# One layer with two mixtures of experts and an attention between them: the first mixture's eight experts combined on VectorE, in a new order of the work

## The chip, the cores and the metric

The program runs on one core of one Trainium2 chip. The core has five engines that work side by side, each through its own list of instructions in order: TensorE (PE, matrix products into PSUM), VectorE (DVE), ScalarE (ACT), GpSimd (POOL) and SyncE (SP, which here issues the DMAs). They wait for one another on semaphores. The metric is the device time of one execution in microseconds (us); of several runs the median counts.

## The reference, cut to what matters

Eight sequences of 512 tokens with 128 channels go through feed-forward, attention and feed-forward, each with a layer norm ahead and a residual behind. A feed-forward sends each token to one of eight experts; an expert takes 512 tokens of all 4096, in order, and those that come later get nothing.

```python
x = x + 0.5 * ffn(layernorm(x), wg, W, b)
x = x + attn(layernorm(x), w_qkv, w_out, b_out)
x = x + 0.5 * ffn(layernorm(x), wg, W, b)

def ffn(x, wg, W, b):                      # tokens xt, T = 4096, E = 8, C = 512
    probs = softmax(xt @ wg)
    mask = one_hot(argmax(probs), E)
    locations = cumsum(mask, axis=0) - mask
    mask = mask * (locations < C)
    gate = sum(probs * mask, axis=-1)
    # dispatch, each expert's product with W[e] plus b[e], and back, weighted by gate

def attn(x, w_qkv, w_out, b_out):          # 16 heads of 8 channels, 8 blocks of 64 queries
    # local: softmax over keys in a window of 64 around each query, within the sequence
    # global: softmax over every 64th key; the two results are added
    return (local + global_) @ w_out + b_out
```

## The kernel before, in words

The work on one sequence is cut into stages named by letters: `x` loads it, `p` norms it for the first feed-forward, `g` gates, `a` is the first feed-forward, `b` the front of the attention (queries, keys, values, and a bound on each query's logits), `c` its back (softmax, weighted sums, projection), `d` the norm ahead of the second feed-forward, `e` and `f` the two halves of that one. A round `i` runs each stage on another sequence (`a` on sequence i, `b` on i-1, `c` and `d` on i-2, `e` on i-3, `f` on i-4), so that 14 rounds, from -2 to 11, do all eight sequences. In rounds 4 to 7 all of `a` to `f` are at work; these are called whole rounds here. Rounds 0 to 3 fill the pipeline, rounds 8 to 11 drain it. Within a round the order on each engine is the one in which its `body` calls the parts; nothing sorts it at run time. The tables in `USES` say in which order the PSUM banks `T`, `Y0`, `Y1`, `O`, `S0` and `S1` are handed from use to use, and the semaphores count by it.

The parts that matter here:

- **Experts** (`experts`, L623 to L625): for each of the four tiles of 128 tokens, three products fill bank `Y0` with the results of experts 0 to 3, and three more fill `Y1` with 4 to 7. A bank is filled again when its reader is done.
- **Combining, stage a.** DVE reads `Y0`: two running sums, `acc` and `odd`, each result times its gate (L1153, L1156), and then their sum (L1165). ACT reads `Y1`: four scaled copies (`scale_experts`, L876). POOL adds these up and adds DVE's sum to them (L486, L489, L492), which gives `x1`. Four tiles to a sequence.
- **Combining, stages e and f.** For sequences 0 to 4 ACT scales all eight results (eight L876 to a tile) and POOL adds them up (L502 to L517). For the last three DVE takes half (`combine_half`).
- **The gate** (`gate`, L579; `route` L1090 and L1092; ACT's exponential `gate_exp` L901; `choose`; `locations` L590; `keep`, up to L1130) ends in the gates `gm`, which PE turns (`gates_turned`, L602) and multiplies with the experts' biases (`bias`, L611) into bank `T`; DVE's `residual` (L1139) starts the sums from there.
- **Query and key parts.** DVE's `lower_parts` (L1189, L1191, L1193) gives the lower halves of queries and keys; SP then writes both to DRAM and gathers them into `qx` and `ks` (`stack`, L373 to L385). Only then can PE form the key logits of stage `b` (`logits`, L689, eight blocks, in `S0` and `S1` by turns), of each of which DVE takes the maxima (`block_max`, L1227).
- **The bound** (`query_max`, L1233, two halves): SP carries the maxima to a row of `qx` (`place_max`, L396, L400). The logits of stage `c` of the next round wait for them, block 0 for the first half, block 4 for the second.
- **Norms.** `statistics` on DVE (L1048 to L1056), POOL's power (`rsqrt`, L472), then `layernorm` on DVE (L1078).

## Time and profile before

| | us |
|---|---|
| median of 3 runs | 427.28 (426.43 to 427.83) |
| the profiled execution | 430.66 |
| its span, first to last instruction | 428.9 |
| busy: PE, DVE, ACT, POOL | 354.5, 326.4, 248.9, 176.2 |

The profile is of one execution. "Busy" is the time in which an engine had an instruction under way; an engine in the middle of its list that is not busy waits for a semaphore. Neither PE (83% of the span) nor DVE (76%) is busy throughout, since the first and the last rounds are thin: in 40 equal slices, DVE stands at nine tenths or more in several of the middle ones, and so does PE. The mean granted clock of PE was 0.938 of full speed. The HBM traffic was 61 GB/s over the span.

### The profile page before, as it was taken

How to read it: one execution, taken by the hardware profiler on the slowest of the kernel's cores; microseconds unless marked ns; L12 is line 12 of the kernel's file. 1: busy time of each engine (PE TensorE's matmuls, PEld its weight loads, DVE VectorE, ACT ScalarE, POOL GpSimd, SP SyncE). 2: the span in 40 equal slices, each digit the busy share in tenths (PEclk: the TensorE clock that was granted, in tenths of full speed). 3: DMA queues.
4: the chain of work that ended last, by engine and by line, in shares of the span. 5: the costliest groups of instructions: out<-in, count | busy, mean ns of one | idle time of the engine just before them, and what ended most of it. 6: DMA issues, size and time to landing. Idle time of an engine off the chain costs nothing.

```text
span 428.9 us, 11659 instructions
## 1 busy us (share of the span) xinstructions
PE 354.5 (83%) x4419; PEld 241.4 (56%) x4419; DVE 326.4 (76%) x969; ACT 248.9 (58%) x600; POOL 176.2 (41%) x255
## 2 busy tenths in 40 slices
PE   0393685989798999899989998999999989799673
PEld 0222434856675576557755775576757676656420
DVE  6555679588947996999699969895889589845563
ACT  0332531765465749675976587668767786257233
POOL 4534034015210664367345825481547252213225
PEclk9996876899979999999999999999899999889979
DMA  5800393060024000610061006000520060000000
GB/s 170 180 29 0 119 226 73 20 173 28 4 82 134 4 3 6 188 50 3 5 190 50 3 6 189 27 3 3 161 57 3 5 190 26 5 2 28 0 26 26
DMA packets 26780, 26.76 MB, mean 62 GB/s; under 512 B 3940, under 2 KB 22436, under 8 KB 26724
## 3 DMA queue, kind: packets, MB, share of 16 engines
q1 hardware_dynamic: 26724, 26.01, 22.1%
q8 instruction: 36, 0.59, 0.6%
q14 instruction: 20, 0.16, 0.1%
HBM read 17.09 MB, written 8.91 MB: 61 GB/s over the span
## 4 chain that ended last, share of the span: by engine, by line
PE 47%; DVE 20%; ACT 19%; issue 5%; DMA 5%; POOL 1%; SPq 1%; ACTq 0%; POOLq 0%; DVEq 0%
PE bank_S L689 8%; ACT scaled L876 7%; PE bank_Y L623 5%; PE bank_T L611 4%; PE bank_Y L625 4%; PE bank_Y L624 4%; PE bank_O L708 4%; PE bank_T L579 4%; DVE rmax L1227 4%; ACT pr L891 3%; PE bank_T L650 2%; ACT xt L860 2%; ACT q L915 2%; PE bank_T L569 2%; PE bank_Y L641 2%
## 5 line engine op out<-in xcount | busy, mean ns | idle before, releaser
L876 ACT ACTIVATE scaled<-bank_Y,gms 128x128 f32<-128x128 f32 x336 | 94.2, 395 | 54.7 <-PE bank_Y L625 54.7
L689 PE MATMUL bank_S<-qx,ks 114*128 114x128 f16 (+1 forms) x1024 | 79.3, 227 | 8.5 <-DVE rmax L1227 3.8
L1227 DVE TRANSPOSE_TENSOR_REDUCE rmax<-bank_S 128x32 f32<-128x1024 f32 x64 | 79.2, 1241 | 1.6 <-PE bank_S L689 0.7
L689 PEld LDWEIGHTS bank_S<-qx,ks 114*128 114x128 f16 (+1 forms) x1024 | 67.0, 102 | 22.0 <-DVE rmax L1227 4.7
L891 ACT ACTIVATE pr<-bank_S 128x1024 f32<-128x1024 f32 x64 | 66.0, 1033 | 19.1 <-PE bank_S L689 17.9
L486 POOL TENSOR_TENSOR twos<-scaled 128x256 f32<-128x256 f32 x32 | 23.9, 746 | 84.8 <-ACT scaled L876 84.8
L472 POOL TENSOR_TENSOR rstd<-ve,mhalf 128x4 f32<-128x4 f32 x24 | 24.4, 1015 | 79.4 <-DVE ve L1056 79.4
L623 PE MATMUL bank_Y<-we_hi,xt_lo 128*128 128x512 f16 x128 | 51.7, 404 | 5.8 <-DVE odd L1156 2.1
L624 PE MATMUL bank_Y<-we_hi,xt_hi 128*128 128x512 f16 x128 | 51.5, 402 | 0.0
L625 PE MATMUL bank_Y<-we_lo,xt_hi 128*128 128x512 f16 x128 | 51.2, 400 | 0.0
L502 POOL TENSOR_TENSOR fours<-scaled 128x512 f32<-128x512 f32 x20 | 26.1, 1305 | 37.1 <-ACT scaled L876 37.1
L708 PE MATMUL bank_O<-pr,va 128*9 128x64 f32 x2048 | 40.6, 221 | 0.0
L708 PEld LDWEIGHTS bank_O<-pr,va 128*9 128x9 f32 x2048 | 29.4, 91 | 16.8 <-issue 14.4
L623 PEld LDWEIGHTS bank_Y<-we_hi,xt_lo 128*128 128x128 f16 x128 | 12.9, 101 | 39.0 <-issue 22.6
L569 PE MATMUL bank_T<-cst,xn 128*128 128x128 f32 x96 | 19.3, 315 | 18.8 <-DVE onesb L1042 10.1
L1078 DVE TENSOR_SCALAR xn<-x,mv,rstd 128x128 f32<-128x128 f32 x96 | 26.1, 342 | 10.4 <-POOL rstd L472 10.4
L1156 DVE SCALAR_TENSOR_TENSOR acc<-bank_Y,gms,acc 128x128 f32<-128x128 f32 x64 | 21.7, 340 | 8.6 <-PE bank_Y L625 7.9
L569 PEld LDWEIGHTS bank_T<-cst,xn 128*128 128x128 f32 x96 | 12.7, 152 | 24.2 <-DVE onesb L1042 10.1
L860 ACT ACTIVATE bt<-bank_Y 128x128 f32<-128x128 f32 x32 | 8.8, 274 | 27.0 <-PE bank_Y L727 27.0
L499 POOL TENSOR_TENSOR twos<-scaled 128x256 f32<-128x256 f32 x12 | 8.8, 729 | 36.5 <-ACT scaled L876 36.5
L1090 DVE TENSOR_REDUCE lmax<-bank_T 128x4 f32<-128x32 f32 (+1 forms) x11 | 2.3, 207 | 27.5 <-PE bank_T L579 27.5
L1048 DVE BATCH_NORM_STATS2 st<-x 128x6 f32<-128x128 f32 x96 | 20.5, 276 | 3.5 <-POOL x L492 2.0
(117 smaller groups left out, 715.4 us busy)
## 6 DMA issues: line engine op xcount, KB each, us to landing
ks<-k_parts SPq DMA_DIRECT2D x16, 384.0 KB, 5.2
k_parts<-k SPq DMA_DIRECT2D x8, 432.0 KB, 2.7
q_parts<-q SPq DMA_DIRECT2D x8, 384.0 KB, 2.4
qx<-q_parts SPq DMA_DIRECT2D x16, 192.0 KB
x<-in_x SPq DMA_DIRECT2D x8, 256.0 KB, 3.0
out<-y SPq DMA_DIRECT2D x8, 256.0 KB, 2.4
ks<-in_k_rows SPq DMA_DIRECT2D x2, 768.0 KB
qx<-in_q_rows SPq DMA_DIRECT2D x2, 768.0 KB
```

Source lines behind the costliest of these rows:

```text
L472: nc.gpsimd.tensor_tensor(rstd[f][:, :], ve[f][:, :], mhalf[:, :], ALU.pow).then_inc(sems[f"rstd_ready{f}"], 1)
L502: nc.gpsimd.tensor_tensor(fours[:, :, :], scaled[1][:, t % 2, 0:4, :], scaled[1][:, t % 2, 4:8, :], ALU.add)\
L569: last = nc.tensor.transpose(T[:, t * P:(t + 1) * P], xn[f][:, t, :], ident)
L623: nc.tensor.matmul(out, lo, we_hi[:, cols], start=True, stop=False, skip_group_check=True)
L624: nc.tensor.matmul(out, hi, we_hi[:, cols], start=False, stop=False, skip_group_check=True)
L625: nc.tensor.matmul(out, hi, we_lo[:, cols], start=False, stop=True, skip_group_check=True).then_inc(full[f"Y{n}"], 1)
L689: last = nc.tensor.matmul(bank[s][:, c * P:(c + 1) * P], ks[pb][0:rows, c, n % 2, (n // 2) * P:(n // 2 + 1) * P], qx[pb][0:rows, c, :, n * ...
L708: last = nc.tensor.matmul(O[32 * c:32 * c + VW, j * P + (n % 2) * W:j * P + (n % 2 + 1) * W], va[pb][:, n, h, :], pr[n % 2][:, h, :], star ...
L876: last = nc.scalar.activation(scaled[f][:, t % 2, slot, :], bank[n][:, (e - first) * P:(e - first + 1) * P], ACT.Copy, scale=gms[:, t, f, ...
L891: nc.scalar.activation(pr[n % 2][:, :, :].rearrange("p h w -> p (h w)"), bank[s][:, :], ACT.Exp).then_inc(read[s], 1)
L1078: nc.vector.tensor_scalar(xn[f][:, t, :], src[:, t, :], mv[f][:, t, 0:1], rstd[f][:, t:t + 1], ALU.subtract, ALU.mult)\
L1227: nc.vector.tensor_reduce(rmax[:, n // 4, :, n % 4, :], bank[s][:, :].rearrange("p (h v q) -> p h v q", v=2, q=32), AX.X, ALU.max, apply_t ...
```

## The change

In stage `a`, DVE now takes all eight results: after the four of `Y0` it goes on with the four of `Y1` into the same two running sums, and its last addition writes `x1` itself. ACT no longer scales for stage `a`, and POOL no longer adds for it (its `combine` is gone). So a tile takes nine instructions of DVE where it took five, and no longer four of ACT and three of POOL. A bank `Y1` of stage `a` is now released by DVE. Stages `e` and `f` combine as before. The order of the calls on PE, ACT, DVE and POOL is another one throughout, and `USES` goes with it.

```diff
 USES = {
-    "Y0": "b_q f_exp2 b_v0 f_exp3 a_exp0 a_exp1 a_exp2 a_exp3 e_exp0 e_exp1 c_wo0 c_wo1 c_wo2 c_wo3".split(),
+    "Y0": "b_q f_exp2 f_exp3 b_v0 e_exp0 a_exp0 a_exp1 a_exp2 e_exp1 a_exp3 c_wo0 c_wo1 c_wo2 c_wo3".split(),
...
-            def combine(r, t):
-
-                pool.wait_ge(read["Y1"], r.emptied("Y1", f"a_exp{t}"))
-                nc.gpsimd.tensor_tensor(twos[0][:, :, :], scaled[0][:, t % 2, 0:2, :], scaled[0][:, t % 2, 2:4, :], ALU.add)\
-                    .then_inc(pool_steps["a"], 1)
...
             def combine(r, t):
 
-
+                if t == 0 and r.ran("a", 2):
+                    dve.wait_ge(sems["x1b_ready"], r.last("x1b_ready", "a", 2))
+                    dve.wait_ge(sems["xn_ready1"], r.last("xn_ready1", "a", 2))
                 dve.wait_ge(read["T"], r.emptied("T", "a_bias"))
                 dve.wait_ge(full["Y0"], r.filled("Y0", f"a_exp{t}"))
                 marks = {}
-                for e in range(E // 2):
-                    src = Y0[:, e * P:(e + 1) * P]
-                    if e >= 2:
+                for e in range(E):
+                    src = (Y0 if e < E // 2 else Y1)[:, e % (E // 2) * P:(e % (E // 2) + 1) * P]
+                    if e == E // 2:
+                        dve.wait_ge(full["Y1"], r.filled("Y1", f"a_exp{t}"))
+                    if e == E // 2 + 1:
+                        dve.wait_ge(read["Y0"], r.emptied("Y0", f"a_exp{t}"))
+                    elif e >= 2:
                         dve.wait_ge(steps["a"], r.step("a", marks[e - 2]))
...
-                dve.wait_ge(steps["a"], r.step("a", marks[2]))
-                dve.wait_ge(read["Y0"], r.emptied("Y0", f"a_exp{t}"))
-                nc.vector.tensor_tensor(acc[0][:, t, :], acc[0][:, t, :], odd[0][:, t, :], ALU.add).then_inc(sems["first_four_ready"], 1)
+                dve.wait_ge(steps["a"], r.step("a", marks[E - 2]))
+                dve.wait_ge(read["Y1"], r.emptied("Y1", f"a_exp{t}"))
+                nc.vector.tensor_tensor(x1[r.buf("a")][:, t, :], acc[0][:, t, :], odd[0][:, t, :], ALU.add).then_inc(sems["x1_ready"], 1)
```

In the order of a round, four places matter. On DVE, `lower_parts` now stands ahead of `route` instead of behind it, and the maxima 0 to 3 stand ahead of all four tiles of stage `a`, where they stood between them; three tiles then follow in a row, and the fourth comes behind maxima 4 and 5. On PE, the key logits 0 to 2 stand ahead of stage `a`'s bias and experts, and the weighted sums 0 and 1 of stage `c` ahead of the queries' product. On ACT, the scalings of the second feed-forward's third tile and one exponential of stage `c` stand ahead of `gate_exp`; and `upper_tokens` of stage `e` (L896) stands ahead of the exponentials 4 and 5, where it stood behind them. On POOL, the power for stage `p` moved from the head of a round to behind `add_bias`.

PE in round 1, from the last counting product of the gate (`hotb`) on; `S0` and `S1` take key logits, `T` the turned gates and then the bias, `Y0` and `Y1` the first tile's experts. Before:

```order
L594 MATMUL bank_T<-hotb,onesb 128x16 x4
L602 MATMUL bank_T<-cst,gm_all 128x128
L611 MATMUL bank_T<-bexp_s,gmt 128x512
L623 MATMUL bank_Y0<-we_hi,xt_lo0 128x512
L624 MATMUL bank_Y0<-we_hi,xt_hi0 128x512
L625 MATMUL bank_Y0<-we_lo,xt_hi0 128x512
L623 MATMUL bank_Y1<-we_hi,xt_lo0 128x512
L624 MATMUL bank_Y1<-we_hi,xt_hi0 128x512
L625 MATMUL bank_Y1<-we_lo,xt_hi0 128x512
L689 MATMUL bank_S0<-qx0,ks0 128x128 x8
```

And now, in the same place:

```order
L578 MATMUL bank_T<-hotb,onesb 128x16 x4
L673 MATMUL bank_S0<-qx0,ks0 128x128 x8
L586 MATMUL bank_T<-cst,gm_all 128x128
L673 MATMUL bank_S1<-qx0,ks0 128x128 x8
L673 MATMUL bank_S0<-qx0,ks0 128x128 x8
L595 MATMUL bank_T<-bexp_s,gmt 128x512
L673 MATMUL bank_S1<-qx0,ks0 128x128 x8
L607 MATMUL bank_Y0<-we_hi,xt_lo0 128x512
L608 MATMUL bank_Y0<-we_hi,xt_hi0 128x512
```

Four blocks of key logits moved ahead of the first tile's experts, and the first of them ahead of the turned gates.

DVE in a whole round, one tile of stage `a` with its neighbours (`rmax` are key maxima). Before:

```order
L1139 TENSOR_TENSOR acc0<-bank_T,x0_1 128x512
L1156 SCALAR_TENSOR_TENSOR acc0<-bank_Y0,gms,acc0 128x128
L1153 TENSOR_SCALAR odd0<-bank_Y0,gms 128x128
L1156 SCALAR_TENSOR_TENSOR acc0<-bank_Y0,gms,acc0 128x128
L1156 SCALAR_TENSOR_TENSOR odd0<-bank_Y0,gms,odd0 128x128
L1165 TENSOR_TENSOR acc0<-acc0,odd0 128x128
L1227 TENSOR_REDUCE rmax<-bank_S0 128x16x2
```

And now, the fourth tile with the maxima ahead of it:

```order
L1215 TENSOR_REDUCE rmax<-bank_S1 128x16x2
L1230 RECIPROCAL rl1<-bank_T 128x16
L1232 TENSOR_TENSOR ol1<-bank_T,rl1 128x128
L1142 SCALAR_TENSOR_TENSOR acc0<-bank_Y0,gms,acc0 128x128
L1139 TENSOR_SCALAR odd0<-bank_Y0,gms 128x128
L1142 SCALAR_TENSOR_TENSOR acc0<-bank_Y0,gms,acc0 128x128
L1142 SCALAR_TENSOR_TENSOR odd0<-bank_Y0,gms,odd0 128x128
L1142 SCALAR_TENSOR_TENSOR acc0<-bank_Y1,gms,acc0 128x128
L1142 SCALAR_TENSOR_TENSOR odd0<-bank_Y1,gms,odd0 128x128
L1142 SCALAR_TENSOR_TENSOR acc0<-bank_Y1,gms,acc0 128x128
L1142 SCALAR_TENSOR_TENSOR odd0<-bank_Y1,gms,odd0 128x128
L1153 TENSOR_TENSOR x1_0<-acc0,odd0 128x128
```

The tile is longer by the four steps on `Y1`, and its last row writes `x1`.

## Rows read from the trace of the kernel before

**Rows 1.** Windows, one per round: length, busy PE, PEld, DVE, ACT, POOL, clock
```profile
38.00:76.10 38.10, 27.12 (x154) 16.55 (x155) 28.03 (x80) 12.39 (x30) 9.79 (x15) 0.72 0.49 118
76.10:113.60 37.50, 33.13 (x511) 25.12 (x509) 30.48 (x92) 22.75 (x46) 9.81 (x15) 0.96 0.23 64
113.60:158.80 45.20, 41.57 (x539) 30.25 (x537) 35.44 (x109) 28.02 (x64) 16.69 (x24) 0.92 0.18 53
203.00:247.00 44.00, 40.72 (x551) 28.44 (x550) 38.17 (x109) 31.87 (x80) 23.25 (x32) 1.00 0.21 60
```

**Rows 2.** Waits of DVE in the whole round from 203 to 247 us
```profile
DVE lmax L1090 <- PE bank_T L579: 1.9, 1, 1.9
DVE xn L1078 <- POOL rstd L472: 1.0, 1, 1.0
DVE acc L1156 <- PE bank_Y L625: 0.5, 2, 0.3
DVE vge L1219 <- PE bank_T L666: 0.5, 2, 0.2
DVE gms L1128 <- ACT scaled L876: 0.4, 1, 0.4
```

**Rows 3.** The chain of waits, its shares by line, of the page
```profile
PE bank_S L689 8%; ACT scaled L876 7%; PE bank_Y L623 5%; PE bank_T L611 4%; PE bank_Y L625 4%; PE bank_Y L624 4%; PE bank_O L708 4%; PE bank_T L579 4%; DVE rmax L1227 4%; ACT pr L891 3%; PE bank_T L650 2%; ACT xt L860 2%; ACT q L915 2%; PE bank_T L569 2%; PE bank_Y L641 2%
```

**Rows 4.** Timeline of DVE: a key maximum and one tile of the first feed-forward
```profile
188.01 1.24 DVE L1227 TRANSPOSE_TENSOR_REDUCE rmax<-bank_S 128x32 f32<-128x1024 f32 x1
189.18 0.31 DVE L1156 SCALAR_TENSOR_TENSOR acc<-bank_Y,gms,acc 128x128 f32<-128x128 f32 x1
...
189.92 0.34 DVE L1156 SCALAR_TENSOR_TENSOR odd<-bank_Y,gms,odd 128x128 f32<-128x128 f32 x1
190.36 0.29 DVE L1165 TENSOR_TENSOR acc<-acc,odd 128x128 f32<-128x128 f32 x1
190.57 0.68 DVE L1139 TENSOR_TENSOR acc<-bank_T,x 128x512 f32<-128x512 f32 x1
```

**Rows 5.** Timeline of DVE: operations with POOL at work (213, 220) and without (83)
```profile
83.73 0.68 DVE L1189 TENSOR_TENSOR q<-qf,q 128x512 f16<-128x512 f32 x1
...
213.05 1.51 DVE L1189 TENSOR_TENSOR q<-qf,q 128x512 f16<-128x512 f32 x1
214.49 1.21 DVE L1191 TENSOR_TENSOR k<-kf,k 128x512 f16<-128x512 f32 x1
...
220.41 0.23 DVE L1128 SCALAR_TENSOR_TENSOR gms<-top,prob 128x64 f32<-128x64 f32 x1 [0.40 <-ACT scaled L876]
220.55 1.30 DVE L1130 SCALAR_TENSOR_TENSOR gm_all<-top,prob 128x64 f32<-128x64 f32 x1
```

**Rows 6.** Timeline of ACT and PE at the gate of a whole round
```profile
210.50 2.17 ACT L876 ACTIVATE scaled<-bank_Y,gms 128x128 f32<-128x128 f32 x8
...
210.66 1.95 PE L579 MATMUL bank_T<-wg_s,xt 128*128 128x8 f32 x16
```

**Rows 7.** Timeline of DVE, PE: from query parts and maxima to the logits
```profile
46.45 0.69 DVE L1189 TENSOR_TENSOR q<-qf,q 128x512 f16<-128x512 f32 x1 [0.36 <-ACT q L915]
...
94.55 0.62 PE L689 MATMUL bank_S<-qx,ks 112*128 112x128 f16 x8 [0.58 <-DMA ks<-k_parts]
...
108.77 0.28 DVE L1233 TENSOR_REDUCE nmax<-bank_O 128x32 f16<-128x128 f32 x1
...
114.02 0.62 PE L689 MATMUL bank_S<-qx,ks 114*128 114x128 f16 x8 [0.28 <-DMA qx<-max_parts]
```

**Rows 8.** Timeline of DVE in the first round
```profile
16.66 1.77 DVE L1111 CAST hotb<-hot 128x32 bf16<-128x32 f32 x1
...
35.30 0.87 DVE L1048 BATCH_NORM_STATS2 st<-x 128x6 f32<-128x128 f32 x4 [1.99 <-POOL x L492]
```

**Rows 9.** Timeline of PE and DVE in round 9
```profile
372.64 1.89 PE L689 MATMUL bank_S<-qx,ks 114*128 114x128 f16 x16 [1.67 <-DMA qx<-max_parts]
...
389.85 0.69 DVE L1084 TENSOR_TENSOR xt_lo<-xt,xt_hi 128x512 f16<-128x512 f32 x1 [2.85 <-ACT xt_hi L896]
```

More of the change, by code:

```diff
@@ L163, in build @@
         odd = [sb(f"odd{f}", [P, TILES, P]) for f in range(2)]
-        scaled = [sb(f"scaled{f}", [P, 2, (1 + f) * E // 2, P]) for f in range(2)]
+        scaled = sb("scaled", [P, 2, E, P])
         fours = sb("fours", [P, 4, P])
-        twos = [sb(f"twos{f}", [P, 2, P]) for f in range(2)]
-        ones = [sb(f"ones{f}", [P, P]) for f in range(2)]
+        twos = sb("twos", [P, 2, P])
+        ones = sb("ones", [P, P])
         nt = sb("nt", [P, KEYS])
@@ L740, in body @@
                     logits(r, "c", 0)
+                    logits(r, "c", 1)
                 if b:
@@ L772, in body @@
                 if c:
-                    weigh(r, 2)
-                    weighed_turned(r, 0)
                     weigh(r, 3)
                     logits(r, "c", 5)
+                if b:
+                    logits(r, "b", 0)
                 if g:
                     gates_turned(r)
-                if c:
-                    out_turned(r, 0)
+                if b:
+                    logits(r, "b", 1)
+                if e:
+                    bias(r, 1, "e")
+                if b:
+                    logits(r, "b", 2)
@@ L781, in body @@
+                if e:
+                    experts(r, 1, "e", 0)
                 if a:
                     bias(r, 0, "a")
+                if b:
+                    logits(r, "b", 3)
+                if c:
+                    weigh(r, 4)
+                if a:
                     experts(r, 0, "a", 0)
                 if b:
-                    logits(r, "b", 0)
-                if e:
-                    bias(r, 1, "e")
+                    logits(r, "b", 4)
                 if a:
                     experts(r, 0, "a", 1)
-                if c:
-                    weigh(r, 4)
@@ L792, in body @@
                 if b:
-                    logits(r, "b", 1)
+                    logits(r, "b", 5)
                 if a:
                     experts(r, 0, "a", 2)
+                if b:
+                    global_turned(r)
+                if c:
+                    weigh(r, 5)
+                if e:
+                    experts(r, 1, "e", 1)
+                if b:
+                    maxima_turned(r, 0)
+                if c:
+                    weighed_turned(r, 1)
+                if a:
+                    experts(r, 0, "a", 3)
@@ L875, in scale_experts @@
                         slot = e - E // 2 if halved else e
-                        last = nc.scalar.activation(scaled[f][:, t % 2, slot, :], bank[n][:, (e - first) * P:(e - first + 1) * P], ACT.Copy,
+                        last = nc.scalar.activation(scaled[:, t % 2, slot, :], bank[n][:, (e - first) * P:(e - first + 1) * P], ACT.Copy,
                                                     scale=gms[:, t, f, e:e + 1])
@@ L954, in body @@
                     exp(r, 0)
+                    exp(r, 1)
                 if b:
@@ L1159, in combine @@
                         ins.then_inc(read["Y0"], 1)
+                    elif e == E - 1:
+                        ins.then_inc(read["Y1"], 1)
                     else:
@@ L1277, in body @@
                 p, g, a, b, c, d, e, f = (s in r.stages for s in "pgabcdef")
+                if c:
+                    normalise(r, 0)
+                if f and r.halved("f"):
+                    combine_half(r, "f", 2)
                 if p:
                     statistics_x(r)
[L1280 to L1283 removed]
                 if b:
@@ L1286, in body @@
                 if g:
+                    route(r)
                     choose(r)
@@ L1320, in body @@
                     block_max(r, 2)
+                if a:
+                    residual(r, 0, "a", x0[r.buf("a")])
+                if b:
+                    block_max(r, 3)
+                if a:
+                    combine(r, 0)
                 if e and r.halved("e"):
                     combine_half(r, "e", 0)
+                if a:
+                    combine(r, 1)
+                    combine(r, 2)
+                if b:
+                    block_max(r, 4)
+                    block_max(r, 5)
                 if c:
                     normalise(r, 1)
+                if a:
+                    combine(r, 3)
                 if b:
-                    block_max(r, 3)
+                    query_max(r, 0)
                 if a:
```

211 lines of the change are left out of this document (78 added, 133 removed).

## The prediction, made before the result was known

> **What bounds the kernel now.** I read the page's slices first: PE and DVE are both at nine tenths in the middle, and neither is anywhere else. So I cut the span where each round's first norm of stage `a` starts [rows 1]. A whole round lasts 44.0 us, with PE busy for 40.7, DVE for 38.2, ACT for 31.9 and POOL for 23.3; rounds 1 and 2 last 38.1 and 37.5 and leave DVE idle for 10 and 7. The reader should see two engines near the limit in a whole round and two with room. The change gives time to the two with room and takes it from DVE. The waits of DVE in a whole round come next [rows 2]: 4.3 us in all, of which 1.9 are for the gate's product and 1.0 for POOL's power. What is left, 44.0 - 4.3 = 39.7 us, is DVE's own sequence, including gaps between steps. Last the chain of waits [rows 3]: it runs through PE, DVE and ACT in turn, with 7% on ACT's scalings of all three stages. So no one engine sets the round; PE and DVE do by handing banks back and forth.
>
> **The change, part by part.**
>
> *Four more steps to a tile.* In a tile the first step starts at 189.18 and the fourth at 189.92, so a step takes 0.25 us of DVE, though it is busy for 0.34 [rows 4]. Sixteen steps to a round are +4.0 us on DVE. The final addition stays (it only writes elsewhere). In eight rounds that is 32 us of DVE, against nothing on the path from what leaves ACT and POOL, except where DVE waits for them. ACT loses sixteen scalings to a round (eight take 2.17 us [rows 6], so some 4.3), POOL twelve sums; both were idle beside DVE and PE [rows 1], so I count nothing for them by themselves.
>
> Here a rule speaks against the change. The eight scalings of ACT take 2.17 us, 0.27 each [rows 6], and a DVE step 0.25 [rows 4]: reading PSUM costs the two the same here. The Trainium skill, Perfetto Trace Analysis, section Optimizing Scalar/DVE Operations, gives DVE about 125 ns of access overhead on PSUM and ScalarE about 51. By that a step would cost DVE 0.07 more than ACT, an estimate of +1.2 us to a round beside the sum; the rows deny it.
>
> *DVE and POOL.* At 213 and 220 us, with POOL adding, the query part takes 1.51 us, the key part 1.21 and the gates' product 1.30; the first takes 0.68 at 83 us with POOL still, and the gates' twin of the same size 0.23 [rows 5]. That is 0.83 + 0.53 + 1.07 = 2.4 us of stall to a whole round. In the new order the two parts come before the second feed-forward's scalings are done, and the gates later than its sums, so all three find POOL still: -2.4. In exchange `xt_lo` of stage `a` falls among the sums of tile 3: +0.65, the stall of the query part scaled down a little. The steps of `combine` read one operand from PSUM; row 189.92 is as long as the others while POOL was at work, so they pay nothing.
>
> The rule behind this is in the Trainium skill, SBUF — State Buffer, section Who interferes with whom: an instruction of VectorE with two SBUF inputs waits for GpSimd to finish its reading one. The trace agrees by those stalls. By it alone the sum would be the same.
>
> *New waits of DVE in a whole round.* Laid end to end in the new order: the gate's product starts 0.16 us after the scalings of the second feed-forward [rows 6], now with an exponential of stage `c` between these and the gate's own. It reads as many columns as eight scalings, in one instruction, so I take half of their 2.17: about 1.0. That comes out 0.75 us after `route` is done. The gate's product itself is late by 0.7, since the query parts no longer stand behind `route`. The global logits come 0.4 late, `xt_hi` of stage `a` 0.55, the bias 0.3. Together 2.7, where the waits of before other than the power came to 3.3; the power's 1.0 stays. Bounds for the new ones: 0.5 (what the bias and the banks need at least) to 5 (twice my value, since each wait is passed on to PE).
>
> So a whole round: 39.7 + 4.0 - 2.4 + 0.65 + 2.7 + 1.0 = 45.65, and about 0.3 less for small operations that POOL stalled too: 45.3, which is +1.3 us. PE, busy for 40.7 [rows 1], has the room. Four whole rounds: +5.2. Round 3 has no `f`, so its scalings and sums aren't in the way: 44.8 for 45.2, -0.4.
>
> *Round 0.* A cast of 32 columns takes 1.77 us, as POOL clears buffers at the time, and DVE later waits 1.99 for POOL's last sum of the first feed-forward [rows 8]. POOL no longer waits for the second power before it clears, so the clearing is over before the cast: -1.4, the cast keeping some 0.4. The last wait of 1.99 goes, and four more steps and the addition come, 1.4: -0.6. Together -2.0, bounds -3.5 and 0. The power itself comes after stage `a`'s now, and takes its microsecond beside the first norm.
>
> *Rounds 1 and 2.* Here lies most of the loss. From the query part's start to the first key logits the gather takes 10.8 us (83.73 to 94.55, the latter a wait for the DMA [rows 5, 7]). Before, the biases, the first tile and DVE's first combining ran in that time. Now PE has key logits 0 to 2 ahead of the bias, and the turned gates behind logits 0; DVE has maxima 0 to 3 ahead of every tile. So nothing of stage `a` runs in the shadow, and all of it behind it. Round 1: the query part starts at 46.45 - 2.0 = 44.45 [rows 7], logits 0 at 55.3, the first maximum 0.66 later. From there DVE needs eight maxima at 1.17 (188.01 to 189.18), the residual 0.7, four tiles at 1.39 + 1.0, and 2.0 for statistics and small parts, an estimate: 21.6 us [rows 4]. It is done at 77.6, and the norm that stood at 76.1 is 1.5 late. Round 2: its first logits wait for the first maxima's way through DRAM, 5.25 us (108.77 to 114.02 [rows 7]); these maxima are now taken behind the fourth tile, at 73.5, so the logits start at 78.8, 2.7 behind the cut of 76.1. With the two weighted sums ahead of the queries' product (0.6, an estimate) the query part starts at 83.7 + 3.3 = 87.0, logits 0 at 97.8, maxima at 98.5; DVE's work from there is the 21.6 and 2.2 for stage `c`'s parts, an estimate from the round's 30.5 busy, so 122.3 against 113.6: the loss has grown to +8.7. Bounds: +4 if the gather lands earlier or a block overlaps, +12 if PE, left still for five microseconds, comes back at the lower clock, as it stood at 0.72 in round 1 [rows 1].
>
> *The drain.* In round 9 PE waits 1.67 us for maxima, and DVE 2.85 for `xt_hi` behind two exponentials [rows 9]. The first maxima of round 8 now come sooner, ahead of a tile's half-combining: the 1.67 goes, and some 0.6 before it, -2.3. `xt_hi` moved ahead of both exponentials, and 2.0 of the 2.85 go with them. Together -4.3, bounds -6 and 0.
>
> **The sum.** +8.7 - 0.4 + 5.2 - 4.3 = +9.2 us on the profiled execution, whose 430.66 (1.76 around its span) would be 439.9. That execution is 3.4 above the median of 427.28, and I carry the difference over: 436.5.
>
> **Rivals.** *DVE closes up.* With the stalls gone and no new wait but the power and half a microsecond, a round is 39.7 + 4.0 - 2.4 + 1.0 + 0.5 - 0.3 = 42.5. For it: ACT and POOL have room to be early everywhere; against it: the gate's path still goes through ACT's scalings of `f`. Then round 3 gives -2.7, four whole rounds -6.0, the drain -4.3, with the same +8.7: 423.0, faster. It decides from a whole round under 43.0.
>
> *Whole rounds stay at 44.0.* PE's waits for ACT's releases fall as DVE's rise, the round being a handing back and forth: 8.7 - 0.4 - 4.3 = +4.0, 431.3. For it: PE's room of 4 us; against it: DVE's 41 us of work with the power's wait leave under 3 for all others.
>
> *PE's clock falls in whole rounds.* In 113.6 to 158.8 the clock stood at 0.92 with PE's round longer by a microsecond [rows 1]. If waits for DVE bring that into each of five rounds, at 1.5 to 2 us: 445. For it: PE now waits for banks before nearly every tile; against: each such wait is under half a microsecond.
>
> **How the numbers follow.** Chances: the forecast 0.60, DVE closing up 0.15, rounds unchanged 0.13, the clock 0.12. 0.3% is 1.3 us, about what a measurement can tell from no change. Faster: 0.15 and 0.02 of the rest; within: 0.07, from the lower ends of the forecast and of unchanged rounds (a ramp at +4 and the drain in full give 427); slower 0.76. The forecast's own range is 430 to 443 (the ramp's and the drain's bounds, not all at once); the 8-in-10 range takes in most of the clock's case and the lower end, 425 to 446.
>
> **What would show it.** The windows of the whole rounds at 45 us, with DVE busy for 40 or more. Query and key parts at 0.7 us, the gates' product at 0.3. In rounds 1 and 2 a DVE idle for some three to five microseconds ahead of the first key maximum, and PE waiting for `ks`, with all four tiles behind. Round 0's cast at 0.2. In round 9 no wait for `xt_hi`. The prediction is wrong if whole rounds end under 44 us, or if the key logits of rounds 1 and 2 don't wait.

## The result: slower by 4.7%, and the profile after

The kernel after takes 446.75 us (median of 4 runs, 445.5 to 449.0) against 426.86 for before on the same chip: ratio 1.047, 95% interval 1.0436 to 1.0504. The forecast was 436.5, range 425 to 446. The sign and the whole rounds came as forecast, the size did not. Ratios and intervals, here and below, leave out executions that lie over 1.5% above the fastest of their kernel. The profiled execution takes 445.5 us, its span 443.7 (before: 430.66 and 428.9), so the two traces differ by 14.8 us and the medians by 19.9.

The windows of after, cut at the same events as [rows 1] (length; busy PE, PEld, DVE, ACT, POOL; granted clock; DMA share; GB/s), rounds 1, 2, 3 and a whole round:

```profile
35.70:79.00 43.30, 27.75 (x151) 17.81 (x151) 32.22 (x95) 7.82 (x14) 3.15 (x3) 0.74 0.43 103
79.00:125.60 46.60, 39.56 (x510) 28.78 (x510) 34.71 (x108) 18.58 (x30) 4.38 (x5) 0.84 0.17 52
125.60:170.90 45.30, 40.36 (x539) 28.85 (x538) 39.05 (x125) 23.97 (x48) 10.09 (x12) 0.96 0.19 53
216.40:261.60 45.20, 41.54 (x551) 28.46 (x550) 40.01 (x125) 27.88 (x64) 16.22 (x20) 1.00 0.20 59
```

The whole round has grown by 1.2 us and its VectorE has 1.8 us more to do; ACT and POOL have 4.0 and 7.0 us less, and the round is longer all the same. Round 2 has grown by 9.1, at a granted clock of 0.84 where before had 0.96. VectorE's waits in that whole round (in all, times, longest), which answer [rows 2]:

```profile
DVE xn L1058 <- POOL rstd L471: 1.2, 1, 1.2
DVE lmax L1070 <- PE bank_T L563: 1.0, 1, 1.0
DVE lsum L1078 <- ACT lexp L887: 0.6, 1, 0.6
DVE acc L1119 <- PE bank_T L595: 0.3, 1, 0.3
DVE xt_lo L1064 <- ACT xt_hi L882: 0.2, 1, 0.2
DVE lgm L1191 <- PE bank_T L634: 0.2, 1, 0.2
DVE rl L1230 <- PE bank_T L701: 0.2, 1, 0.2
```

The operations that POOL had stalled in [rows 5], in VectorE's timeline of after, and the one that now falls among POOL's sums (`xt_lo`):

```profile
224.79 0.69 DVE L1177 TENSOR_TENSOR q<-qf,q 128x512 f16<-128x512 f32 x1
225.39 0.69 DVE L1179 TENSOR_TENSOR k<-kf,k 128x512 f16<-128x512 f32 x1
...
232.03 1.24 DVE L1064 TENSOR_TENSOR xt_lo<-xt,xt_hi 128x512 f16<-128x512 f32 x1 [0.23 <-ACT xt_hi L882]
...
235.90 0.22 DVE L1110 SCALAR_TENSOR_TENSOR gm_all<-top,prob 128x64 f32<-128x64 f32 x1
```

The parts take 0.69 for 1.51 and 1.21, the gates 0.22 for 1.30, `xt_lo` 1.24 for 0.69. The Trainium skill, SBUF — State Buffer, section Who interferes with whom, has an instruction of VectorE with two SBUF inputs contend with one of GpSimd that reads SBUF; the trace agrees in both directions. Last the shares of the chain by line, for [rows 3]:

```profile
DVE acc L1142 9%; DVE rmax L1215 7%; DMA ks<-k_parts 7%; PE bank_S L673 6%; PE bank_T L595 4%; DVE odd L1142 4%; ACT scaled L862 4%; PE bank_Y L616 4%; PE bank_O L692 3%; DMA q_parts<-q 3%; ACT pr L877 3%; PE bank_Y L607 2%; DVE st L1028 2%; PE bank_T L553 2%; PE bank_Y L609 2%
```

VectorE's steps and maxima now lead, and the gather of the keys (`ks<-k_parts`), absent from [rows 3], stands third.

### The profile page after: what moved, and what is told of

Its sections match the earlier page's. It is cut to its first block, busy times and chain, and to the rows that moved or that the text cites. A ratio compares the mean times of both kernels' runs of the same rounds, so it can differ in the third digit from the quotient of the medians.

```text
span 443.7 us, 11539 instructions
## 1 busy us (share of the span) xinstructions
PE 359.9 (81%) x4419; PEld 242.1 (55%) x4419; DVE 348.7 (79%) x1097; ACT 215.1 (48%) x472; POOL 122.1 (28%) x159
## 4 chain that ended last, share of the span: by engine, by line
DVE 35%; PE 31%; DMA 11%; ACT 10%; issue 8%; SPq 3%; POOL 1%; DVEq 0%; POOLq 0%; ACTq 0%
DVE acc L1142 9%; DVE rmax L1215 7%; DMA ks<-k_parts 7%; PE bank_S L673 6%; PE bank_T L595 4%; DVE odd L1142 4%; ACT scaled L862 4%; PE bank_Y L616 4%; PE bank_O L692 3%; DMA q_parts<-q 3%; ACT pr L877 3%; PE bank_Y L607 2%; DVE st L1028 2%; PE bank_T L553 2%; PE bank_Y L609 2%
## 5 line engine op out<-in xcount | busy, mean ns | idle before, releaser
L673 PE MATMUL bank_S<-qx,ks 114*128 114x128 f16 (+1 forms) x1024 | 77.4, 225 | 9.2 <-DMA ks<-k_parts 6.5
L877 ACT ACTIVATE pr<-bank_S 128x1024 f32<-128x1024 f32 x64 | 65.1, 1044 | 37.9 <-PE bank_S L673 37.9
L673 PEld LDWEIGHTS bank_S<-qx,ks 114*128 114x128 f16 (+1 forms) x1024 | 65.2, 101 | 30.6 <-issue 10.0
L862 ACT ACTIVATE scaled<-bank_Y,gms 128x128 f32<-128x128 f32 x208 | 57.7, 401 | 22.9 <-PE bank_Y L609 22.3
L607 PE MATMUL bank_Y<-we_hi,xt_lo 128*128 128x512 f16 x128 | 51.3, 401 | 11.4 <-DVE odd L1142 5.8
L1142 DVE SCALAR_TENSOR_TENSOR acc<-bank_Y,gms,acc 128x128 f32<-128x128 f32 x128 | 43.9, 343 | 3.4 <-PE bank_Y L609 2.2
L607 PEld LDWEIGHTS bank_Y<-we_hi,xt_lo 128*128 128x128 f16 x128 | 13.2, 103 | 43.7 <-issue 18.9
L846 ACT ACTIVATE pgt<-bank_T 128x512 f32<-128x512 f32 x8 | 4.8, 597 | 62.8 <-PE bank_T L643 62.8
L1142 DVE SCALAR_TENSOR_TENSOR odd<-bank_Y,gms,odd 128x128 f32<-128x128 f32 x96 | 32.8, 342 | 0.0
L553 PE MATMUL bank_T<-cst,xn 128*128 128x128 f32 x96 | 17.3, 306 | 18.3 <-DVE onesb L1022 10.1
L930 ACT ACTIVATE osb<-bank_O 128x512 f32<-128x512 f32 x32 | 19.1, 595 | 14.0 <-PE bank_O L692 13.6
L595 PE MATMUL bank_T<-bexp_s,gmt 64*128 64x512 f32 x32 | 21.6, 761 | 2.1 <-ACT gmt L846 2.1
L709 PE MATMUL bank_Y<-pgt,vge 128*128 128x128 f32 x64 | 14.7, 312 | 9.6 <-DVE odd L1142 5.3
```

Of the source, the lines that this page charges most:

```text
L553: last = nc.tensor.transpose(T[:, t * P:(t + 1) * P], xn[f][:, t, :], ident)
L595: nc.tensor.matmul(T[:, :], gmt[:, :], bexp_s[:, f, :, :].rearrange("r t c -> r (t c)"), start=True, stop=True, skip_group_check=True).the ...
L607: nc.tensor.matmul(out, lo, we_hi[:, cols], start=True, stop=False, skip_group_check=True)
L673: last = nc.tensor.matmul(bank[s][:, c * P:(c + 1) * P], ks[pb][0:rows, c, n % 2, (n // 2) * P:(n // 2 + 1) * P], qx[pb][0:rows, c, :, n * ...
L862: last = nc.scalar.activation(scaled[:, t % 2, slot, :], bank[n][:, (e - first) * P:(e - first + 1) * P], ACT.Copy, scale=gms[:, t, f, e:e ...
L877: nc.scalar.activation(pr[n % 2][:, :, :].rearrange("p h w -> p (h w)"), bank[s][:, :], ACT.Exp).then_inc(read[s], 1)
```

## Experiments

Lengths of rounds in us, from VectorE's timelines: round 0 ends at the first norm of stage `a`'s result; round 1 runs from there to the masked global values (`vge`), the others from `vge` to `vge`; the rest runs to the end of the span. A row stands for one execution, the last column for the median of several. In the text, brackets behind a time hold its ratio to before on the same chip and that ratio's 95% interval; on the chips used, before took 426.4 to 427.8 us.

| kernel (profiled execution) | round 0 | 1 | 2 | 3 | mean of 4-7 | rest | median us |
|---|---|---|---|---|---|---|---|
| before | 38.0 | 37.9 | 37.5 | 45.1 | 44.05 | 94.1 | 426.9 |
| before, again | 37.3 | 39.4 | 37.6 | 45.4 | 44.0 | 92.9 | 430.6 (one) |
| after | 35.7 | 43.1 | 46.6 | 45.2 | 45.35 | 91.6 | 446.75 |
| after, again | 35.7 | 42.2 | 48.8 | 46.2 | 45.4 | 91.7 | 446.8 (of two) |
| e1 combining alone | 36.8 | 40.9 | 40.5 | 46.2 | 47.2 | 92.9 | 447.3 |
| e3 first rounds in old order | 35.7 | 42.4 | 40.8 | 49.3 | 45.5 | 91.8 | 442.8 |
| e4 five steps | 33.9 | 41.1 | 47.5 | 43.3 | 43.7 | 91.6 | 434.4 |
| e5 start alone | 35.8 | 39.2 | 37.3 | 43.6 | 44.0 | 92.4 | 425.4 |
| e8 gather 4 us slower | 35.7 | 46.6 | 53.0 | 51.6 | 51.5 | 102.0 | 496.1 |
| e9 after, TensorE kept busy | 35.7 | 41.7 | 45.6 | 44.3 | 45.3 | 92.6 | 443.2 |
| e10 e8, TensorE kept busy | 35.8 | 45.6 | 50.1 | 48.2 | 48.7 | 94.5 | 473.7 |
| e16 before's order, filled | 33.4 | 33.4 | 38.7 | 43.6 | 44.0 | 90.0 | 420.4 |
| e17 the same and round 10 | 34.8 | 33.0 | 40.5 | 43.8 | 44.0 | 89.2 | 416.95 |
| e18 after, filled | 35.0 | 39.1 | 46.0 | 44.9 | 45.2 | 91.8 | 440.7 |

### Is it the order or the steps?

The theory after the result had two prices: the new order costs rounds 1 and 2, the added steps the whole rounds. Its rival: the steps cost everything.

**e1**: after's `combine` in before's order.

```diff
-                for e in range(E // 2):
-                    src = Y0[:, e * P:(e + 1) * P]
+                for e in range(E):
+                    src = (Y0 if e < E // 2 else Y1)[:, e % (E // 2) * P:(e % (E // 2) + 1) * P]
...
-                    scale_experts(r, 0, "a", 0)
...
-                    combine(r, 0)
-                    combine(r, 1)
-                    combine(r, 2)
-                    combine(r, 3)
```

(the first on VectorE, then one of four calls on ScalarE, then GpSimd's.)

> The order of before on every engine, with VectorE adding all eight experts of the first feed-forward and without ScalarE's scalings and GpSimd's sums for it. Theory (two prices: the new order costs rounds 1 and 2, the added VectorE steps cost the whole rounds): rounds 1 and 2 stay within 2 us each of before's 38.1 and 37.5 us, the whole rounds take 45 to 46 us against 44.0; 435 to 440 us in all. Rival (the 16 added steps of 0.26 us are the whole price, in each of eight rounds, whatever the order): rounds 1 and 2 of 42 us or more, 444 to 449 us.

447.3 us (1.0469, 1.0411 to 1.0528), the same as after: the rival's time, but neither theory's rounds. Rounds 1 and 2 grow by 3.0 each, not to 42 and more, and the whole rounds by 3.2, twice what mine gave them. The window of a whole round of e1:

```profile
211.30:258.60 47.30, 41.28 (x551) 28.08 (x549) 41.62 (x123) 27.71 (x64) 16.56 (x20) 1.00 0.20 56
```

So the steps in before's order cost 3.2 us to a whole round. After's order gives 1.9 of it back (45.35), and 1.1 in round 0, and takes 2.2 and 6.1 more in rounds 1 and 2; over the run the two come out even (447.3 and 446.75).

**e2**: before's combining in after's order (`USES` and all bodies of after; ScalarE's scalings of `a` behind those of `e`, GpSimd's sums likewise).

> The order of after on every engine, with the combining of before (ScalarE scales experts 4 to 7, GpSimd adds them; these are put into after's order where their banks come free). Theory (two prices): rounds 1 and 2 are long as in after (43 and 46 us) because the key gather and the gather of the maxima stand open on TensorE, the whole rounds are near before's 44 us; 436 to 442 us. Rival (the added steps are the whole price): 424 to 428 us, as before or a little less for the earlier start.

457.7 us (1.0679, 1.0592 to 1.0767), worse than both theories. An order made for one way of combining is a bad one for the other; where I put the scalings is part of that time, so it doesn't price after's order.

**e3**: rounds up to 2 in before's order.

```diff
             def body(r):
+                if r.i <= EARLY:                  # EARLY = 2, on PE, ACT and DVE
+                    return early_body(r)
```

> After, with rounds -2 to 2 of TensorE, ScalarE and VectorE in before's order (VectorE still adds all eight experts) and every later round in after's. Theory (two prices): rounds 1 and 2 give back 9 to 12 of the 14.3 us that they are longer than in before; 434 to 438 us. Rival (the added steps make these rounds long): at most 3 us less than after, 443 to 447 us.

442.8 us (1.0379, 1.0316 to 1.0441), just under the rival's 443: rounds 1 and 2 give back 6.5 of the 9 to 12 us that the theory wanted, and round 3, the first in the new order, takes 4.1 of them again (49.3 for 45.2). In the new order a sequence's tiles wait for its keys' gather and four maxima, so they stand later in the round; it looks as if that shift is paid once, in whichever round first has it, which is read from the order and was not tested apart.

**e4**: three of VectorE's steps to a tile left out.

```diff
-                for e in range(E):
+                for e in range(E // 2 + 1):
```

> After, where VectorE adds only experts 0 to 4 of the first feed-forward (experts 5 to 7 are left out of the sum: 12 steps of 0.26 us, 3.1 us a round). Theory (VectorE bounds the whole rounds of after): they fall from 45.3 to 42.5 to 44 us, and rounds 1 and 2 by 2 to 3 us each, as the tiles stand on their chain; 430 to 436 us. Rival (TensorE, with its own waits in the new order, bounds the whole rounds): they stay at 44.5 us or more, and only rounds 1 and 2 gain; 439 to 443 us.

434.4 us (1.0187, 1.0122 to 1.0251). Whole rounds lose 1.6 us for 3.1 us of steps: VectorE sets them, and from 43.7 on something else does; what, was not tested. Round 1 loses 2.0. Round 2 seems to lose nothing (47.5 for 46.6), but here its key gather started 5.5 us behind the write of the key parts, in the first execution of after 4.2; against after's second execution, whose gather was as late, it loses 1.3 (48.8).

### The gather and the clock

**e6**: the first maxima folded ahead of tile 3 (`query_max(r, 0)` before `combine(r, 3)`).

> After, where VectorE negates and folds the first half's maxima (nmax) before tile 3 of the first feed-forward instead of behind it, 2.5 us earlier in each round. Theory (round 2 of after is late because its first logits wait 5.5 us for these maxima to come back by two transfers): the norm that ends round 2 comes 1.5 to 2.5 us sooner, the whole rounds keep 45.2 to 45.5 us; 444 to 445.3 us. Rival (TensorE's slow clock behind the key gather makes round 2 long): it comes less than 0.7 us sooner; 446 to 447 us.

447.95 us (1.0483, 1.0422 to 1.0545): no gain. TensorE's wait at the head of round 2 stays at 5.6 us and is now put down to `rmax`: TensorE turns the second half's maxima first, and these are not done sooner. Against after's second execution, with a gather as late as here, round 2 gains nothing either (49.5 for 48.8). The rival's time came out, and a microsecond more, though that doesn't show its reason.

**e7**: matmuls nobody reads ahead of the first key logits, in banks `O` (round 1) and `S0` (round 2).

```diff
+                if r.i == 1:
+                    warm(r, "O", "b_mt0", 0, 8)
+                if r.i == 2:
+                    warm(r, "S0", "b_s0", 0, 5)
                 if b:
                     logits(r, "b", 0)
```

> After, with extra matmuls ahead of the first key logits, whose results nobody reads: 8 in round 1, 5 in round 2, of 512 columns each, so that TensorE has work while the gather of the keys runs. Theory (the rest of the miss in rounds 1 and 2 is the granted clock, low from the gather to the second tile): the logits, bias and experts behind the gather run at the high clock, VectorE's waits there (4.0 us in round 2, about 3.5 us in round 1) fall by half or more; 442 to 445 us. Rival (the gather itself and the order behind it make the waits, at either clock): 446 to 448 us.

447.2 us (1.0473, 1.0398 to 1.0548): nothing. In round 2 the five ran from 97.8 to 99.1, then TensorE stood 2.3 us more for a gather that was late here, and the logits behind took 1.04 us for eight, as at the low clock. In round 1 the eight ran from 51.3 to 53.2, then TensorE stood 1.25 and 1.16 us for the keys, and the bias took 2.07. **e9** runs eight in both rounds, in bank `T` (`warm(r, "T", "g_gmt", 8, 8)`). The reason that its expectation gives for e7, banks that came free too late, was wrong: e7's matmuls were over before the keys came, while e9's eight in round 1 start at 53.2 and end as its logits begin (54.95).

> After, with 8 matmuls of 512 columns, whose results nobody reads, between the routing product and the first key logits in rounds 1 and 2, in the bank that is free there already (in the run before, they stood in banks that came free only as the gather landed). Theory (the clock is low behind the gather because TensorE stands still during it, and rounds 1 and 2 are 3 us longer than forecast for that): the bias behind the first logits of round 2 takes 1.1 us instead of 2.07, VectorE's first tile starts 1.5 to 3 us sooner behind the first maximum; 442 to 445 us. Rival (the clock is low there from the 5.5 us wait at the round's start, or the transfers alone make the rounds long): bias at 2.07, 446 to 449 us.

443.2 us (1.0381, 1.033 to 1.0433), as the theory said. Round 2 of after at the gather, TensorE's timeline: the logits that wait for its two halves, and the bias.

```profile
98.77 0.62 PE L673 MATMUL bank_S<-qx,ks 112*128 112x128 f16 x8 [1.13 <-DMA ks<-k_parts]
...
100.05 1.72 PE L673 MATMUL bank_S<-qx,ks 112*128 112x128 f16 x16 [0.55 <-DMA ks<-k_parts]
101.70 2.07 PE L595 MATMUL bank_T<-bexp_s,gmt 64*128 64x512 f32 x2
```

VectorE's timeline of after there: the first maximum, the residual, the first tile's first step.

```profile
99.42 1.25 DVE L1215 TRANSPOSE_TENSOR_REDUCE rmax<-bank_S 128x32 f32<-128x1024 f32 x1 [1.71 <-PE bank_S L673]
...
103.81 0.69 DVE L1119 TENSOR_TENSOR acc<-bank_T,x 128x512 f32<-128x512 f32 x1 [0.56 <-PE bank_T L595]
...
107.25 0.35 DVE L1142 SCALAR_TENSOR_TENSOR acc<-bank_Y,gms,acc 128x128 f32<-128x128 f32 x1 [1.23 <-PE bank_Y L609]
```

That stretch of after as a window:

```profile
98.70:107.00 8.30, 7.68 (x71) 4.40 (x72) 5.57 (x5) 1.72 (x4) 0.00 (x0) 0.60 0.15 42
```

TensorE's timeline in e9, the added matmuls and the bias:

```profile
97.30 1.89 PE L545 MATMUL bank_T<-trib,onesb 128*128 128x512 bf16 x8
...
101.54 1.12 PE L595 MATMUL bank_T<-bexp_s,gmt 64*128 64x512 f32 x2
```

VectorE's timeline in e9, the same three:

```profile
99.68 3.51 DVE L1217 TRANSPOSE_TENSOR_REDUCE rmax<-bank_S 128x32 f32<-128x1024 f32 x3 [2.47 <-PE bank_S L673]
103.11 0.65 DVE L1121 TENSOR_TENSOR acc<-bank_T,x 128x512 f32<-128x512 f32 x1
...
104.84 0.31 DVE L1144 SCALAR_TENSOR_TENSOR acc<-bank_Y,gms,acc 128x128 f32<-128x128 f32 x1
```

The window of e9:

```profile
98.70:105.00 6.30, 5.57 (x76) 3.33 (x74) 5.32 (x6) 1.72 (x4) 0.00 (x0) 1.00 0.02 5
```

From the first maximum to the first tile after needs 7.8 us at a granted clock of 0.60, that is mostly at 1.2 GHz, after TensorE had waited for the gather; e9 needs 5.2 at 1.00 (2.4 GHz). The bias takes 2.07 and 1.12. At most 0.55 of the 2.6 is the gather's second half, for which TensorE waits in after and not in e9. The Trainium skill, TensorE: Matmul & The Clock Gate, section HAM oscillation — how this bites in real kernels, tells of a kernel whose short bursts of matmuls begin at the lower clock because each follows a wait for a transfer; these rows agree, with waits of 1.13 and 0.55 us.

**e8**: the key parts written to DRAM twice in a row, so that the gather starts later.

```diff
                 sp.wait_ge(sems["k_in_dram"], r.nth("k_in_dram", 16, "b"))
+                sp.dma_start(k_dram, k3[:, :, :]).then_inc(sems["k_in_dram"], 16)
+                sp.wait_ge(sems["k_in_dram"], r.nth("k_in_dram", 32, "b"))
```

> After, with the write of the key parts issued twice, one behind the other, so that the gather of the keys starts 2.5 to 3 us later in every round. Theory (the key gather stands open in rounds 1 and 2 alone, and is covered in the whole rounds, which VectorE's own work bounds): rounds 1 and 2 grow by 2.5 to 3 us each, the whole rounds by less than 0.4 us; 451 to 454 us. Rival 1 (the new order has put the gather on the path of every round): 2 to 3 us in each of seven or eight rounds; 462 to 470 us. Rival 2 (something else is as late in rounds 1 and 2): under 449 us.

496.1 us (1.1622): my theory fell, and rival 1 was still too small. The gather starts 4 us later (some 7.6 us for 3.6 from the write's issue to the gather's), and the whole rounds grow by 6.1. **e10** adds 14 of the matmuls ahead of the first key logits.

> The kernel with the key parts written twice (496 us, every round 6.2 us longer for transfers that are 4 us longer), with 14 such matmuls ahead of the first key logits in every round. Theory (of the 6.2 us, some 3 are TensorE's clock, which falls while it waits for the gather): whole rounds of 48 to 49 us, a granted clock of 1.00 there, 470 to 480 us. Rival (the 6.2 us are transfers and order alone): whole rounds of 51 us or more, 494 to 500 us.

473.7 us (1.1053, 1.0977 to 1.1129), as the theory said. A whole round of e8 as a window:

```profile
238.30:289.70 51.40, 44.70 (x550) 29.71 (x550) 40.39 (x125) 28.06 (x65) 16.21 (x20) 0.93 0.20 60
```

A whole round of e10:

```profile
229.20:277.70 48.50, 44.44 (x564) 29.67 (x564) 40.00 (x124) 27.77 (x65) 16.19 (x20) 1.00 0.22 64
```

At 1.00 the rounds are 48.7: 4 us of transfer cost 3.4, so the gather has less than 1 us to spare in a whole round of after (an estimate, if all that goes beyond counts in full), and the other 2.7 of e8 were the clock. After's whole rounds stand that close to a second bound.

### What the two profiled executions hid

**e5**: on GpSimd, the power of stage `p` behind `add_bias`, in before.

> Before, with one move on GpSimd: the power for the next input (stage p) is issued after the sum with the output bias instead of at the head of the round. Theory (the cast's stall of 1.4 us and 0.6 us of the tail go, as forecast for round 0): VectorE's norm of round 0 stands at 35.7 to 36.6 us instead of 38.0; 425.0 to 425.7 us against about 427. Rival (what starts earlier waits for the gather or the weights instead): 426.7 to 427.3 us.

425.4 us (0.9968, 0.9945 to 0.9992). The norm stands at 35.78, though VectorE's wait for POOL's last sum is still there (2.00 us): the move gives all of round 0's gain by itself.

**e13** and **e14**: before and after, unchanged, profiled again.

> The kernel before, unchanged, profiled a second time. Theory (its first profiled execution, 3.4 us above the median, was disturbed in round 9, whose length of 29.64 us the forecast took for the drain's price): round 9, from the norm of stage d in it to the next, takes 25.4 to 25.6 us, as in the three kernels that share its last rounds, with no wait for the maxima's transfer; span 424 to 426 us. Rival (the 29.64 belong to the kernel, and the earlier start took them away): 29 us or more, span 428 us or more.

> The kernel after, unchanged, profiled a second time. Theory (its first profiled execution was the fastest of its runs because the write of round 2's key parts took 4.2 us there; in three kernels with the same rounds it took 5.5): round 2 takes 47.5 to 50 us instead of 46.6, the whole rounds 45.2 to 45.5 again; span 444.5 to 447 us. Rival (46.6 is its normal length, the other kernels' own edits made theirs longer): 46.3 to 47 us, span 443 to 444.5 us.

Round 9 of before as a window, from one norm of stage `d` to the next, in the first execution:

```profile
373.90:403.50 29.60, 25.74 (x403) 17.03 (x401) 15.35 (x60) 16.36 (x36) 7.58 (x13) 0.91 0.04 11
```

The same in e13:

```profile
375.20:401.60 26.40, 22.79 (x395) 15.39 (x392) 15.35 (x60) 15.17 (x35) 7.60 (x14) 1.00 0.05 13
```

Nearly the same instructions took 3.2 us longer in the first, at a clock of 0.91. The theory's length for round 9 came within a microsecond (TensorE still waits 0.8 us for the maxima, where the theory had no wait), its span did not: e13 took 430.6 us again, this time with a round 1 of 39.4. So both profiled executions of before lie above the median of the runs beside them, by 3.4 and 4.0 us, and not by the same rounds; where the rest of e13's 4.0 lies stays open. After's second took 448.0, with a round 2 of 48.8, as expected. SyncE's issues in that round of after, the write of the key parts and their gather:

```profile
90.10 0.33 SPq L375 DMA_DIRECT2D k_parts<-k  x1
...
94.30 1.26 SPq L384 DMA_DIRECT2D ks<-k_parts  x2
```

The same in e14:

```profile
89.34 0.33 SPq L375 DMA_DIRECT2D k_parts<-k  x1
...
94.83 1.26 SPq L384 DMA_DIRECT2D ks<-k_parts  x2
```

The gather follows the write by 4.2 us and by 5.5, in other runs of this order by 3.6 to 5.5. In this round nothing stands beside it, so it moves the end. The keys' own write is not what the gather waits for. SyncE gathers the queries first, and waits for their write (`q_parts`) ahead of both gathers; its wait in after, and then in e14:

```profile
SPq L377 <- DMA q_parts<-q: 1.4, 1, 1.4
```

```profile
SPq L377 <- DMA q_parts<-q: 3.4, 1, 3.4
```

In both the keys' gather is issued right behind the queries'. Why the writes take some 2 us longer in e14 is open.

**e11** and **e12**: on e5, the masked keys (`kge`) made ahead of the query and key parts; then also `upper_tokens(r, 1, "e")` behind `global_exp`.

> Before, with the power of stage p moved as in the run of that move alone, and the masked keys of the global attention (kge) made ahead of the query and key parts on VectorE instead of behind them. In before's whole rounds TensorE waits 1.4 us for kge. Theory (TensorE is what before's whole rounds wait for most, 40.7 of 44 us busy): 0.7 to 1.3 us less in each of five rounds, 419 to 422 us. Rival (VectorE and ScalarE are as late a step later): 424.5 to 426 us, what the first move gives alone.

> The same, and ScalarE makes the upper half of the second feed-forward's tokens (xt_hi of stage e) behind the global exponential, two exponentials and a pair sooner, as after does. Theory (this is the part of the drain's gain that after showed, 2.8 us in the last rounds): 1.5 to 3 us less than without it, 416 to 420 us. Rival (in whole rounds the exponentials and the turned gates that it passes come later, 0.5 us or more in each): the same or 1 to 2 us more than without it.

425.6 (0.9977, 0.9941 to 1.0012) and 425.8 us (0.996, 0.993 to 0.999): the rival both times. TensorE's wait of 1.4 us for `kge` is gone from e11, and it waits 1.2 us one step later, for the shifted global logits. Round 9 of e11 as a window:

```profile
371.70:397.20 25.50, 21.84 (x357) 14.69 (x355) 15.30 (x61) 14.65 (x34) 7.61 (x13) 1.00 0.05 13
```

VectorE's timeline in it:

```profile
383.53 0.69 DVE L1084 TENSOR_TENSOR xt_lo<-xt,xt_hi 128x512 f16<-128x512 f32 x1 [2.86 <-ACT xt_hi L896]
```

The window of e12:

```profile
373.40:398.90 25.50, 21.82 (x357) 14.68 (x355) 15.32 (x61) 14.65 (x34) 7.99 (x14) 1.00 0.05 13
```

VectorE's timeline in e12:

```profile
382.27 0.68 DVE L1084 TENSOR_TENSOR xt_lo<-xt,xt_hi 128x512 f16<-128x512 f32 x1
```

The wait of 2.86 for `xt_hi` goes, and the round is as long as with it: it was idle time off the path. After's round 9, without the wait as well, is longer than either, though the windows don't hold quite the same products (341 matmuls for 357):

```profile
391.10:417.90 26.80, 21.85 (x341) 15.09 (x333) 14.76 (x60) 14.55 (x34) 7.61 (x13) 1.00 0.04 12
```

### A version that beats both

**e15** to **e18** fill TensorE's standstills with matmuls of 512 columns that nobody reads; e15, e16 and e17 do so on e5, e18 on after. The first of the calls:

```diff
+            def fill(n, use, i, k):
+                pe.wait_ge(read[n], PLACES[n][use, i] + 1)
+                for _ in range(k):
+                    nc.tensor.matmul(bank[n][:, 0:SEQ], onesb[:, :], trib[:, :].unsqueeze(1).broadcast_to([P, TILES, P]), start=True, stop=True,
+                                     skip_group_check=True)
...
+                if r.i == 1:
+                    fill("O", "b_mt0", 1, 24)
                 if b:
                     turn(r, 1, "b_nt", "b")
```

> Before with the power of stage p moved, and 24 matmuls of 512 columns, whose results nobody reads, ahead of round 1's first turn, where TensorE stands still for 6.3 us and comes back at the low clock. Theory (the clock has a price in before's first rounds as well): the products of round 1 for query and key take 1.0 us instead of 1.92, the gate's 1.1 instead of 1.72; 2 to 4 us less than with the move alone, 421.5 to 423.5 us. Rival (the next standstill in round 1, 1.6 and 0.9 us long, takes it back): 424.5 to 425.5 us.

> The same, with such matmuls also in the other standstills of rounds 0 and 1 (6 ahead of the gate in round 0, 6 and 3 ahead of the routing product and the turned gates in both, 5 ahead of key logits 4 and of logits 6 in round 1). Theory: round 0 shorter by 1 to 2 us, rounds 1 and 2 by 3 to 5 us together against the move alone; 418.5 to 421.5 us. Rival (VectorE's own work, not TensorE's clock, sets rounds 0 and 1 once the head of round 1 is filled): as with the 24 alone, within 0.7 us.

> Before's order with the moved power and all the fillings of rounds 0 and 1 (420.4 us), and 6, 3 and 9 more such matmuls in round 10: ahead of the second feed-forward's turn, its gate and its turned gates, where TensorE waits 1.6, 0.7 and 2.0 us and the bias behind takes 1.9 us for 1.1. Theory (the last round pays for the low clock too): 1 to 2.5 us less than without them, 418 to 419.5 us. Rival (VectorE's and ScalarE's chain through the gate sets the last round, at either clock): within 0.6 us.

> After, with the fillings of the clock run (8 matmuls behind the routing product of rounds 1 and 2) and those that helped before's order in rounds 0 and 1. Theory (the clock is one price, the place of the gather another, and they add up: before falls by 6 us with its fillings, after by 8 to 10): 437 to 440 us, whole rounds 45.2 to 45.5 as ever. Rival (once the clock holds, the gather in rounds 1 and 2 costs nothing any more): 431 to 434 us.

e15: 425.85 us (0.9966, 0.9937 to 0.9995), the rival's outcome, 0.35 above its range; its 24 matmuls did not hold the clock, as the key product of round 1 still took 1.91 us for the 1.0 of the theory. e16: 420.4 (0.9855, 0.9818 to 0.9892), as the theory said. e17: 416.95 (0.9746, 0.9698 to 0.9794), below the theory's 418 to 419.5; its last rounds are 0.8 us shorter than e16's in the two traces, of which e16's is the fastest of its runs (416.9) and e17's the slowest (419.1); so the 3.5 us between the medians are not accounted for. e17 is faster than both kernels, by some 11 and 30 us. The granted clock in the 40 slices of the page of after:

```profile
PEclk9996669786998999999999999999999999999959
```

And of e17:

```profile
PEclk9999997999999998999999999999999999999999
```

e18: 440.7 (1.0336, 1.026 to 1.0411), just above the theory's 437 to 440. The fillings take 6.0 us from after and, from e5 to e16, 5.0 from before's order. So the clock is not all that makes after slower than before: at 1.00 in both, a whole round of e18 is 1.2 us longer than one of e16, and its rounds 1 and 2 are 5.7 and 7.3 longer (6.0 and 5.5 longer than e17's). How much of these two is clock stays open, for e18 does not hold it throughout. Its round 2 as a window, and the first two stretches of it, behind TensorE's wait of 2.9 us for the maxima:

```profile
74.00:120.10 46.10, 38.85 (x518) 29.26 (x518) 34.53 (x109) 18.54 (x30) 4.45 (x5) 0.89 0.18 52
74.00:78.00 4.00, 3.46 (x37) 2.86 (x41) 2.53 (x11) 1.88 (x3) 1.22 (x2) 0.50 0.03 3
78.00:82.00 4.00, 4.00 (x68) 3.03 (x57) 0.00 (x0) 2.09 (x5) 0.00 (x0) 0.65 0.01 2
```

Round 2 of e16:

```profile
66.80:105.50 38.70, 33.65 (x511) 25.76 (x512) 30.41 (x92) 22.82 (x46) 9.79 (x15) 0.96 0.21 62
```

Matmuls at the head of round 2, which would tell, were not tried.

## Why the prediction was wrong, point by point

- **Whole rounds, +1.3 each: right**, 45.35 and 45.4 for 45.3, and by its terms: waits 2.5 besides the power (forecast 2.7), stalls of 2.4 gone, `xt_lo` +0.56 (0.65). What it didn't see is how near the next bounds lie (e4: 1.6 us below; e10: the gather, under 1). The rival of a falling clock gave 445, near the result, but not by what happened: whole rounds ran at 1.00.
- **Round 0, -2.0: measured -2.3.** Its parts were not as split: the POOL move alone gives -2.2 (e5), the combining alone -1.2 (e1), and they don't add up.
- **Rounds 1 and 2, +10.7 together: measured +14.3**, cumulative +12.0, the upper bound that was given. The gather stood open as forecast (logits 0 at 54.5 and 98.8 for 55.3 and 97.8). What failed is the stretch behind it: 21.6 and 23.8 us from the first maximum to the norm were 23.9 and 26.2. They were summed from rows at full speed and left out that TensorE comes back from the gather at the low clock. With matmuls in the gap they were 22.0 and 23.5 (e9), 21.7 and 24.2 (e18). The low clock was named as the upper bound and left out of the sum. It was tied there to a TensorE left still for five microseconds; TensorE stood 2.2 and 1.1 us for the first keys, and the stretch behind ran at the low clock all the same. VectorE's idle time ahead of the first maximum, named as a sign at three to five us, was 1.7 in both rounds.
- **Round 3, -0.4: measured +0.1**, small.
- **The drain, -4.3: measured -2.5, and -1.3 against e13, -0.8 against e5.** Both terms failed. Waits of 1.67 and 2.85 in [rows 9] were read as length. Both are gone from after, yet its round 9 takes 26.8 us, and e11's, with the wait of 2.86 in place, 25.5.
- **"I carry the difference over": failed by 4.7 us.** Before's trace lay 3.4 above its median, after's 1.25 below. Second executions lay 4.0 and 1.2 above theirs, so no run shows that such a distance carries over from one kernel to another. And the drain's -4.3 was priced on a round that was itself part of that excess, so one long round was taken off twice.

On the trace, 439.9 was forecast and 445.5 measured: +3.6 from rounds 1 and 2, +1.8 from the drain, +0.5 from round 3, -0.3 from round 0. The carry-over adds 4.7, to 446.75 against 436.5.

## What to carry to other kernels

A move of work behind a transfer costs more than the transfer: price the stretch behind the gap at TensorE's low clock, or give TensorE something to do in the gap. A wait in a trace is worth its length only if the round gets shorter without it, and one profiled execution does not tell which of its long rounds belong to the kernel; compare the same round with another execution before a term rests on it. Where a whole round has two engines near the limit, relieving the others need not pay for what one of the two takes on: 4.0 us of steps made a whole round 1.3 us longer in after's order, and 3.2 in before's.
